# An eleventh table looked up by matmul in three of four supertiles, three row buffers instead of four, and a final layer by samples

## The chip, the cores and the metric

The kernel runs on one core of a Trainium2 chip. The metric is the device time in microseconds (us) of that core for one execution, the median over runs. The engines are named as in the profile: PE (TensorE matmul), PEld (its weight load), DVE (VectorE), ACT (ScalarE), POOL (GpSimd), SP (SyncE).

## The reference

A recommendation tower: for each of 2048 samples, 27 rows of 128 floats are looked up in 27 tables, all pairs of them are multiplied (351 dot products), 16 dense features are appended, and three layers follow.

```python
e = jnp.stack([tbl_0[ids[:, 0]], tbl_1[ids[:, 1]], ..., tbl_26[ids[:, 26]]], axis=1)   # 2048 x 27 x 128
z = _L0_rec_ref(e, 27)      # dot = einsum('bnd,bmd->bnm', e, e), the 351 pairs j < i of it
h = jnp.concatenate([z.reshape(2048, -1), dense_ctx], axis=1)
h = jnp.maximum(h @ W_top1 + b_top1, 0.0)      # 367 x 512
h = jnp.maximum(h @ W_top2 + b_top2, 0.0)      # 512 x 256
y = h @ W_top3                                 # 256 x 1
```

All is fp32. Eight tables have 1000 rows, ten have 1250, eight have 12500 and one has 125000.

## The kernel before

**Tiles.** A tile is 128 samples, a supertile (index n, 0 to 3) is four tiles (index t, 0 to 3). Tile (n, t) stands below for tile t of supertile n. The supertile function of each engine is written out for n = 0, a hardware loop (`Fori`) runs it for n = 1 and 2, and it is written out again for n = 3 (on DVE the loop also covers n = 3). POOL's program has no loop.

**Two ways of looking up.** Ten "hot" tables (the eight with 1000 rows and tables 26 and 20 with 1250) are held in SBUF, split into a high and a low part, `table_hi` and `table_lo`, in chunks of 125 rows: 84 chunks. For each supertile DVE writes for each chunk a one-hot matrix `onehot` (125 x 512 samples, line 388, a ring of 4 buffers), and PE multiplies it with the chunk of the high part and of the low part (lines 542 and 544), 168 matmuls of 512 columns, into one of two PSUM banks, `ps_hot`; ACT copies each table's result into `eT` (line 471). The other 17 tables are "cold": for each tile POOL issues 17 indirect DMAs (line 366), one for each table, that gather 128 rows into `rows[t]`. There are 4 such buffers, one for each tile of a supertile, and before it refills `rows[t]` POOL waits until all five groups of the tile that used it last have been transposed.

**PE's order in a supertile.** The 168 lookup matmuls; then for each tile: five groups of transposes of the cold rows (four groups of 4 rows and one of 1, line 554), between them the four parts of layer 1 (line 582) of the tile two back, then layer 2 (line 604) of the tile three back, then half of the dot products (line 570, first into `ps_hot`, then into `ps_dot`), layer 3 (line 625) of the tile three back, and the other half. Groups 0 to 2 (part 0, the first 12 rows) wait for one semaphore, the groups behind them (part 1, the last 5 rows) for a second. ACT and DVE copy the transposed groups in turn into `eT`. Layer 1 of a tile needs its dot products, which SP stores to DRAM and loads back in another layout (`zT`).

**Layer 3.** `w3` (128 x 1) is the stationary operand and `h2` (128 x 128) the moving one; the result is one row of 128 numbers, which ACT copies to SBUF (line 443) and stores (line 447).

**The start.** SP loads the ids of table 0 and then table 0, ACT's queue loads tables 1 and 3. ACT casts a table to its high part (line 424), DVE subtracts (line 375) for the low part, and then the lookup of that table can begin. The raw tables are staged in four places: the two `dots` buffers, `w2` and a buffer `raw` of its own.

Of the kernel before, what the change touches and what calls it, by code (L numbers as in the profile page):

```python
# [19 lines left out]
ST = 4  # L20
# [7 lines left out]
NH, NC = len(HOT), len(COLD)  # L28


CR = 125
CHUNKS = [TABLE_ROWS[f] // CR for f in HOT]
FROM = [sum(CHUNKS[:h]) for h in range(NH + 1)]
NCH = FROM[NH]
CH = max(CHUNKS)
# [29 lines left out]
PART_ROWS = [TG * BACK, NC - TG * BACK]  # L65
NI = 4
NO = 4
NB = 4
LAG1 = 2
# [3 lines left out]
assert ST == 4 and LAG1 < LAG2 < ST and NCH % NO == 0 and NH % 2 == 0  # L73
# [19 lines left out]
def dlrm_tower(nc, x):  # L93
# [4 lines left out]
    with ExitStack() as ctx:  # L98
# [6 lines left out]
        def sem(name):  # L105
# [6 lines left out]
        table_hi = sb("table_hi", [CR, NCH, P], f32r)  # L112
        table_lo = sb("table_lo", [CR, NCH, P], f32r)
# [14 lines left out]
        raw = sb("raw", [CR, CH * P])  # L128

        y = [raw[0:1, P * i:P * i + P] for i in range(2)]  # L130
# [3 lines left out]
                  w2[0:CR, :, :].rearrange("p c n -> p (c n)"), raw[:, :]]  # L134
        staging = [places[h % NB][:, 0:CHUNKS[h] * P].rearrange("p (c d) -> p c d", d=P) for h in range(NH)]
# [18 lines left out]
        raw_ready = [sem(f"raw_ready{h}") for h in range(NH)]  # L154
# [12 lines left out]
        onehot_used = sem("onehot_used")  # L167
        hot_read = [sem(f"hot_read{i}") for i in range(2)]
# [45 lines left out]
        def landed(n, part):  # L214
            return 16 * PART_ROWS[part] * (n + 1)

        def tr_pair(t, g):
            return (NG * t + g) % 2

        def bank_uses(n, t, g):  # L220
            return (NG * ST // 2) * n + (NG * t + g) // 2

        def banks_through(n, t, pair):
            return (NG * ST // 2) * n + (NG * (t + 1) + 1 - pair) // 2
# [10 lines left out]
        def in_table(table, h):  # L235
            return table[:, FROM[h]:FROM[h + 1]]
# [9 lines left out]
        def load_table(engine, h):  # L246
            of = x["hot"][h].rearrange("(p c) d -> p c d", p=CR)
            for at in (slice(0, CR0), slice(CR0, CR)):
                engine.dma_start(staging[h][at], of[at]).then_inc(raw_ready[h], 16)
# [21 lines left out]
        def _(sp):  # L271
# [8 lines left out]

            def load_weights():
                at = 0
# [9 lines left out]

                sp.wait_ge(lo_ready, max(range(2, NH, NB)) + 1)
# [3 lines left out]
            def supertile(n, first=False, final=False):  # L297
                for h in range(NI, NH):
                    if first:
                        sp.wait_ge(lo_ready, h - NB + 1)  # L300
# [34 lines left out]
            load_table(sp, 0)  # L335
# [3 lines left out]
            load_hot_ids(0, 3)  # L339
            sp.dma_start(cold_ids[:, ST:, :], x["cold_ids"][:, ST:, :]).then_inc(cold_ids_ready[1], 16)  # L340
# [9 lines left out]
        def _(pool):  # L350
# [8 lines left out]
            for k in range(NS * ST):  # L359
# [3 lines left out]
                if n:  # L363
                    pool.wait_ge(transposed[t], NG * n)
                for f in range(NC):
                    pool.indirect_dma_start(  # L366
                        out=rows[t][:, f, :], out_offset=None, in_=x["cold"][f][:, :],
                        in_offset=bass.IndirectOffsetOnAxis(ap=cold_ids[:, k, f:f + 1], axis=0),
                    ).then_inc(rows_ready[t][f // (TG * BACK)], 16)

        @block.vector
        def _(dve):
            def split_low(h):
                dve.wait_ge(hi_ready, h + 1)
                dve.tensor_tensor(in_table(table_lo, h), staging[h], in_table(table_hi, h), ALU.subtract)\
                   .then_inc(lo_ready, 1)

            def supertile(n, first=False):
                for h in range(NH):
# [3 lines left out]
                    for c in chunks(h):  # L383
                        if not (first and c < NO):
# [4 lines left out]
                                          ALU.is_equal).then_inc(onehot_ready, 1)  # L389
                for t in range(ST):  # L390
                    i = t % 2

                    for g in range(NG):
                        if tr_pair(t, g) == 1:
                            f = group(g)
                            dve.wait_ge(transposed[t], NG * n + g + 1)
# [16 lines left out]
            with dve.Fori(1, NS) as n:  # L413
                supertile(n)

# [5 lines left out]
        def _(act):  # L421
            def split_high(h):
                act.wait_ge(raw_ready[h], 32)
                act.copy(in_table(table_hi, h), staging[h]).then_inc(hi_ready, 1)
# [11 lines left out]
            def output(n, t, ending=False):  # L436
# [6 lines left out]
                act.copy(y[t % 2], ps_h2[0:1, M2, :]).then_inc(y_ready, 1)  # L443
# [56 lines left out]
            for h in range(NB):  # L500
                split_high(h)
# [204 lines left out]
```

## Time and profile before

| | us |
|---|---|
| runs | 393.64, 395.77, 495.08; median 395.77 |
| profiled execution | 392.75 |
| its span (first to last instruction) | 390.9 |
| PE busy | 343.9 (88%) |
| POOL busy | 278.1 (71%) |
| DVE busy | 204.3 (52%) |
| ACT busy | 117.9 (30%) |

The span is what the trace covers; 1.85 us of the profiled execution lie around it. PE's busy time counts overlapping matmuls once, and "busy" on POOL leaves out the 0.30 us between two gathers. The mean clock that was granted to TensorE was 0.983 of full speed.

### The profile page before, as it was taken

How to read it: one execution, taken by the hardware profiler on the slowest of the kernel's cores; microseconds unless marked ns; L12 is line 12 of the kernel's file. 1: busy time of each engine (PE TensorE's matmuls, PEld its weight loads, DVE VectorE, ACT ScalarE, POOL GpSimd, SP SyncE). 2: the span in 40 equal slices, each digit the busy share in tenths (PEclk: the TensorE clock that was granted, in tenths of full speed). 3: DMA queues.
4: the chain of work that ended last, by engine and by line, in shares of the span. 5: the costliest groups of instructions: out<-in, count | busy, mean ns of one | idle time of the engine just before them, and what ended most of it. 6: DMA issues, size and time to landing. Idle time of an engine off the chain costs nothing.

```text
span 390.9 us, 9654 instructions
## 1 busy us (share of the span) xinstructions
PE 343.9 (88%) x3696; PEld 299.3 (77%) x3696; DVE 204.3 (52%) x422; ACT 117.9 (30%) x188; POOL 278.1 (71%) x280
## 2 busy tenths in 40 slices
PE   0589988883999999997769999998999999998996
PEld 0466667773987889986758888988987889987885
DVE  0699993310299992321159995222288993221200
ACT  1454423320222324323203233332323233333222
POOL 4878787777778777777777777777777777777200
PEclk9999999997999999999969999999999999999999
DMA  7999822565358412455355422266467712344420
GB/s 208 247 211 244 228 63 55 112 144 127 84 113 173 102 49 56 94 137 126 110 98 161 116 71 54 58 135 124 106 131 141 163 47 55 82 99 97 83 40 19
DMA packets 70797, 44.60 MB, mean 114 GB/s; under 512 B 53138, under 2 KB 59666, under 8 KB 70756
## 3 DMA queue, kind: packets, MB, share of 16 engines
q1 hardware_dynamic: 60136, 24.89, 29.0%
q0 software_dynamic: 8704, 17.84, 18.6%
q10 hardware_dynamic: 1916, 1.28, 1.3%
q8 instruction: 32, 0.52, 0.6%
q14 instruction: 9, 0.07, 0.1%
HBM read 38.11 MB, written 5.87 MB: 113 GB/s over the span
## 4 chain that ended last, share of the span: by engine, by line
POOL 69%; issue 21%; PE 4%; DMA 4%; ACT 1%; ACTq 1%; POOLq 0%; SPq 0%
POOL rows L366 69%; DMA dots_scratch<-dots 1%; DMA cold_ids<-in_cold_ids 1%; DMA rows<-in_tbl,cold_ids 1%; PE ps_h L582 1%; DMA zT<-dots_scratch 1%; ACTq L257 1%; PE ps_hot L570 1%; PE ps_dot L570 0%; PE ps_h L604 0%; PE ps_hot L594 0%; PE ps_tr L554 0%; PE ps_tr L594 0%; POOLq L98 0%; PE ps_dot L613 0%
## 5 line engine op out<-in xcount | busy, mean ns | idle before, releaser
L366 POOL DMA_INDIRECT rows<-in_tbl,cold_ids x272 | 277.2, 1019 | 85.6 <-issue 82.6
L542 PE MATMUL ps_hot<-onehot,table_hi 125*128 125x512 f32 x336 | 135.2, 402 | 22.1 <-DVE onehot L388 18.7
L388 DVE TENSOR_SCALAR onehot<-hot_ids,row_number 125x512 fp32r<-125x512 int32 x336 | 147.8, 489 | 8.4 <-PE ps_hot L544 7.5
L544 PE MATMUL ps_hot<-onehot,table_lo 125*128 125x512 f32 x336 | 133.3, 397 | 0.0
L542 PEld LDWEIGHTS ps_hot<-onehot,table_hi 125*128 125x128 f32 x336 | 64.7, 193 | 40.7 <-issue 18.5
L471 ACT COPY eT<-ps_hot 128x512 f32<-128x512 f32 x40 | 45.9, 1148 | 116.7 <-PE ps_hot L544 116.7
L544 PEld LDWEIGHTS ps_hot<-onehot,table_lo 125*128 125x128 f32 x336 | 64.8, 193 | 13.2
L400 DVE COPY eT<-ps_tr 128x512 f32<-128x512 f32 (+1 forms) x40 | 25.2, 630 | 78.3 <-PE ps_tr L554 78.3
L554 PE MATMUL ps_tr<-ident,rows 128*128 128x128 f32 x272 | 44.3, 283 | 15.4 <-DMA rows<-in_tbl,cold_ids 13.2
L582 PE MATMUL ps_h<-zT,w 128*128 128x128 f32 x360 | 50.8, 281 | 2.6 <-DMA zT<-dots_scratch 2.0
L582 PEld LDWEIGHTS ps_h<-zT,w 128*128 128x128 f32 x360 | 45.9, 197 | 3.5 <-DMA zT<-dots_scratch 2.5
L554 PEld LDWEIGHTS ps_tr<-ident,rows 128*128 128x128 f32 x272 | 32.5, 145 | 18.6 <-DMA rows<-in_tbl,cold_ids 11.6
L463 ACT COPY eT<-ps_tr 128x512 f32<-128x512 f32 (+1 forms) x40 | 24.2, 605 | 55.7 <-PE ps_tr L554 52.5
L570 PE MATMUL ps_hot<-eT 128*64 128x54 f32 x1024 | 33.2, 221 | 2.4 <-ACT eT L463 2.4
L570 PEld LDWEIGHTS ps_hot<-eT 128*64 128x64 f32 x1024 | 31.2, 138 | 4.7 <-ACT eT L463 3.2
L570 PEld LDWEIGHTS ps_dot<-eT 128*64 128x64 f32 x1024 | 31.2, 138 | 2.8 <-issue 2.7
L570 PE MATMUL ps_dot<-eT 128*64 128x54 f32 x1024 | 33.1, 221 | 0.0
L211 DVE COPY dots<-ps_hot 128x432 f32<-128x432 f32 x16 | 9.7, 608 | 39.4 <-PE ps_hot L570 32.5
L604 PE MATMUL ps_h<-h,w 128*128 128x128 f32 x240 | 29.4, 276 | 0.4 <-ACT raw L443 0.4
L604 PEld LDWEIGHTS ps_h<-h,w 128*128 128x128 f32 x240 | 28.0, 192 | 0.8 <-ACT h L428 0.7
L211 DVE COPY dots<-ps_dot 128x432 f32<-128x432 f32 x16 | 9.7, 608 | 31.1 <-PE ps_dot L570 27.2
L433 ACT ACTIVATE h<-ps_h,b 128x128 f32<-128x128 f32 x30 | 9.4, 364 | 29.4 <-PE ps_h L604 25.8
(34 smaller groups left out, 82.5 us busy)
## 6 DMA issues: line engine op xcount, KB each, us to landing
hot_ids<-in_hot_ids SPq DMA_DIRECT2D x40, 256.0 KB
dots_scratch<-dots SPq DMA_DIRECT2D x62, 87.8 KB
rows<-in_tbl,cold_ids POOLq DMA_INDIRECT x272, 2.7
zT<-dots_scratch SPq DMA_DIRECT2D x47, 58.5 KB
dots<-in_tbl SPq DMA_DIRECT2D x3, 448.0 KB
dots<-in_tbl SPq DMA_DIRECT2D x2, 560.0 KB
w<-in_tbl SPq DMA_DIRECT2D x2, 448.0 KB
w<-in_w SPq DMA_DIRECT2D x1, 512.0 KB, 10.7
```

Of the source, the lines that this page charges most:

```text
L211: return copy(dots[i][:, :, BS * k:BS * k + BS], of)
L366: pool.indirect_dma_start(out=rows[t][:, f, :], out_offset=None, in_=x["cold"][f][:, :], in_offset=bass.IndirectOffsetOnAxis(ap=cold_ids[: ...
L388: dve.tensor_scalar(onehot[:, c % NO, :], hot_ids[h % NI][0:CR, :], row, None, ALU.is_equal).then_inc(onehot_ready, 1)
L400: dve.tensor_copy(eT[:, i, :, at:at + len(f)], ps_tr[1][:, 0:len(f), :].rearrange("d f s -> d s f"))\
L463: act.copy(eT[:, t % 2, :, at:at + len(f)], ps_tr[0][:, 0:len(f), :].rearrange("d f s -> d s f")).then_inc(tr_read[0], 1)
L471: act.copy(eT[:, :, :, NC + h:NC + h + NH + 1:NH], ps_hot[h % 2][:, :].rearrange("d (a b s) -> d b s a", a=2, b=2))\
L542: pe.matmul(ps_hot[h % 2][:, :], table_hi[:, c, :], onehot[:, c % NO, :], start=(c == FROM[h]), stop=False)
L544: pe.matmul(ps_hot[h % 2][:, :], table_lo[:, c, :], onehot[:, c % NO, :], start=False, stop=(c == FROM[h + 1] - 1)).then_inc(onehot_used, 1)
L554: last = pe.transpose(ps_tr[pair][:, f - TG * g, :], rows[t][:, f, :], ident[:, :])
L570: last = pe.matmul(banks[k][SC * c:SC * c + SC, WN * g:WN * g + WN], own[:, column0(t):column0(t) + SC], e, start=True, stop=True)
L582: last = pe.matmul(ps_h1[:, m, :], w1[0:k, c, m * P:(m + 1) * P], zT[i][0:k, c, :], start=(c == 0), stop=(c == KC - 1))
L604: last = pe.matmul(ps_h2[:, m, :], w2[:, c, m * P:(m + 1) * P], h1[:, c, :], start=(c == 0), stop=(c == M1 - 1))
```

## The change

Table 18 (1250 rows, 10 chunks) becomes an eleventh resident table. In supertiles 0 to 2 it is looked up by matmul, two tiles (256 samples) at a time: `half_lookup(n, 0)` behind the ten tables' lookups, `half_lookup(n, 1)` behind tile (n, 1). Each is 20 matmuls of 256 columns; DVE writes 10 half one-hots for it into the halves of the same ring of 4 buffers, and ACT copies the result with `half_out`. In supertile 3 the table is gathered by POOL as before. So POOL issues 16 gathers per tile in supertiles 0 to 2 and 17 in supertile 3, 260 instead of 272, and PE has four groups of 4 transposes per tile (16 instead of 17) in the first three supertiles.

The row buffers become three, `ROWS_IN = [0, 1, 2, 0]`: tiles 0 and 3 of a supertile share buffer 0. POOL now waits before each group of four gathers for that group's transposes of the tile that used the buffer last.

Table 0 is loaded in two halves, the first on ACT's queue ahead of tables 1 and 3, the second on SP's, each with its own cast and subtraction. The staging place `raw` goes and `w1` takes its part, so `w1`, `w2`, `w3` and `b2` are loaded after the eleventh table has been split.

In layer 3 `h2` becomes the stationary operand and `w3` the moving one (one column), the result stands on 128 partitions, and it is stored as 128 pieces of 4 bytes. DVE's loop now covers n = 1 and 2 only and its last supertile is written out.

```diff
+HALF = 18
-COLD = [f for f in range(NF) if f not in HOT]
+COLD = [f for f in range(NF) if f not in HOT and f != HALF] + [HALF]
+TABLES = HOT + [HALF]
+NX = CHUNKS[NH]
+NGX = (NC - 1) // TG
+ROWS_IN = [0, 1, 2, 0]
+PLACE = [h % NB for h in range(NH)] + [3]
+BEFORE = [max([g for g in range(h) if PLACE[g] == PLACE[h]], default=-1) for h in range(NT)]
...
-        rows = [sb(f"rows{t}", [P, NC, P]) for t in range(ST)]
+        rows = [sb(f"rows{i}", [P, NC, P]) for i in range(max(ROWS_IN) + 1)]
+        half_ids = sb("half_ids", [P, ST * P], i32)
-        y = [raw[0:1, P * i:P * i + P] for i in range(2)]
+        y = [results[:, i:i + 1] for i in range(2)]
-                  w2[0:CR, :, :].rearrange("p c n -> p (c n)"), raw[:, :]]
+                  w2[0:CR, :, :].rearrange("p c n -> p (c n)"), w1[0:CR, :, :].rearrange("p c n -> p (c n)")]
...
@@ sync
             def load_weights():
+                sp.wait_ge(lo_ready, splits(NH))
...
                 if first:
+                    sp.wait_ge(lo_ready, splits(BEFORE[NH]))
+                    load_table(sp, NH)
                     load_weights()
...
+                    if not final and t == 2:
+                        wait(half_onehot_ready, halves(n, 2))
+                        load_half_ids(n + 1)
...
-            load_table(sp, 0)
+            load_table(sp, 0, 1)
...
@@ gpsimd
-                if n:
-                    pool.wait_ge(transposed[t], NG * n)
-                for f in range(NC):
+                n0, t0 = max([(m, u) for m in range(NS) for u in range(ST) if ROWS_IN[u] == ROWS_IN[t] and (m, u) < (n, t)],
+                             default=(-1, 0))
+                for f in range(NC if final else NC - 1):
+                    g = f // TG
+                    if f % TG == 0 and n0 >= 0 and g < groups(n0 == NS - 1):
+                        pool.wait_ge(transposed[t0], NGX * n0 + g + 1)
@@ vector
+            def half_onehots(n, c, pairs):
+                dve.wait_ge(half_ids_ready, 16 * (n + 1))
+                for j in pairs:
+                    if c == 0 and j < NO:
+                        dve.wait_ge(onehot_used, NCH * n + NCH - NO + j + 1)
+                    elif j >= NO:
+                        dve.wait_ge(half_onehot_used, halves(n, c) + 2 * (j - NO + 1))
+                    elif j == 0:
+                        dve.wait_ge(half_onehot_used, halves(n, c))
+                    for b in range(2):
+                        k = 2 * j + b
+                        row = row_number[0:CR, KINDS.index(CHUNKS[NH]), k:k + 1]
+                        dve.tensor_scalar(onehot[:, j % NO, 2 * P * b:2 * P * b + 2 * P],
+                                          half_ids[0:CR, 2 * P * c:2 * P * c + 2 * P], row, None, ALU.is_equal)\
+                           .then_inc(half_onehot_ready, 1)
...
+                if first:
+                    split_low(NH)
+                if not final:
+                    half_onehots(n, 0, range(NX // 2))
...
+                    if not final and t == 1:
+                        half_onehots(n, 1, range(NO))
                     dve.wait_ge(dots_stored[i], STORED * uses(n, t))
...
+                    if not final and t == 1:
+                        half_onehots(n, 1, range(NO, NX // 2))
@@ scalar
+            def half_out(n, c):
+                act.wait_ge(half_onehot_used, halves(n, c) + NX)
...
+                act.copy(eT[:, :, :, at], ps_hot[0][:, 0:2 * P].rearrange("d (i s) -> d i s", i=2)).then_inc(half_read, 1)
...
-                act.copy(y[t % 2], ps_h2[0:1, M2, :]).then_inc(y_ready, 1)
+                act.copy(y[t % 2], ps_h2[:, M2, 0:1]).then_inc(y_ready, 1)
...
+            load_table(act, 0, 0)
             load_table(act, 1)
             load_table(act, 3)
...
@@ tensor
+            def half_lookup(n, c, first):
+                if c == 0:
+                    pe.wait_ge(hot_read[0], hot_uses(n, NH))
...
+                else:
+                    pe.wait_ge(dot_read[0], 2 * tile(n, 1) + 1)
+                for k in range(NX):
+                    j, b = k // 2, k % 2
+                    pe.wait_ge(half_onehot_ready, halves(n, c) + k + 1)
+                    of = onehot[:, j % NO, 2 * P * b:2 * P * b + 2 * P]
+                    pe.matmul(ps_hot[0][:, 0:2 * P], table_hi[:, FROM[NH] + k, :], of, start=(k == 0), stop=False)
+                    pe.matmul(ps_hot[0][:, 0:2 * P], table_lo[:, FROM[NH] + k, :], of, start=False, stop=(k == NX - 1))\
+                      .then_inc(half_onehot_used, 1)
...
-                    last = pe.matmul(ps_h2[0:1, M2, :], w3[:, m:m + 1], h2[:, m, :],
+                    last = pe.matmul(ps_h2[:, M2, 0:1], h2[:, m, :], w3[:, m:m + 1],
...
             def supertile(n, first=False, final=False):
                 lookups(n, first)
+                if not final:
+                    half_lookup(n, 0, first)
                 for t in range(ST):
...
                     products(n, t, 1, first, final)
+                    if not final and t == 1:
+                        half_lookup(n, 1, first)
```

## Rows read from the trace of the kernel before

**Rows 1.** The page: busy time of each engine (us, share, count), and the chain by engine.

```profile
PE 343.9 (88%) x3696; PEld 299.3 (77%) x3696; DVE 204.3 (52%) x422; ACT 117.9 (30%) x188; POOL 278.1 (71%) x280
...
POOL 69%; issue 21%; PE 4%; DMA 4%; ACT 1%; ACTq 1%; POOLq 0%; SPq 0%
```

**Rows 2.** Groups by shape: count | busy us, mean ns of one | idle before, releasers.

```profile
L388 DVE TENSOR_SCALAR onehot<-hot_ids,row_number 125x512 fp32r<-125x512 int32 x336 | 147.8, 489 | 8.4 <-PE ps_hot L544 7.5 <-DMA hot_ids<-in_hot_ids 0.8
...
L542 PE MATMUL ps_hot<-onehot,table_hi 125*128 125x512 f32 x336 | 135.2, 402 | 22.1 <-DVE onehot L388 18.7 <-issue 3.3
...
L604 PEld LDWEIGHTS ps_h<-h,w 128*128 128x128 f32 x240 | 28.0, 192 | 0.8 <-ACT h L428 0.7
...
L625 PE MATMUL ps_h<-h,w 128*1 128x128 f32 x64 | 9.7, 271 | 1.2 <-ACT h L433 1.0
...
L625 PEld LDWEIGHTS ps_h<-h,w 128*1 128x1 f32 x64 | 3.9, 82 | 3.8 <-ACT h L433 1.7 <-ACT h L527 0.4
```

**Rows 3.** Timeline of POOL: start us, us, line, operation [idle before]. Gathers 60, 63, 205, 267, 272.

```profile
87.21 0.94 POOL L366 DMA_INDIRECT rows<-in_tbl,cold_ids  x1 [0.30 <-issue]
...
90.96 0.94 POOL L366 DMA_INDIRECT rows<-in_tbl,cold_ids  x1 [0.30 <-issue]
...
275.77 0.94 POOL L366 DMA_INDIRECT rows<-in_tbl,cold_ids  x1 [0.30 <-issue]
...
357.34 0.94 POOL L366 DMA_INDIRECT rows<-in_tbl,cold_ids  x1 [0.30 <-issue]
...
363.58 0.94 POOL L366 DMA_INDIRECT rows<-in_tbl,cold_ids  x1 [0.30 <-issue]
```

**Rows 4.** Timeline of PE, columns as in rows 3: supertile 0.

```profile
13.74 0.77 PE L542 MATMUL ps_hot<-onehot,table_hi 125*128 125x512 f32 x1 [13.74 <-DVE onehot L388]
...
85.72 2.08 PE L570 MATMUL ps_dot<-eT 128*64 128x54 f32 x64
...
94.08 1.12 PE L554 MATMUL ps_tr<-ident,rows 128*128 128x128 f32 x4 [6.28 <-DMA rows<-in_tbl,cold_ids]
...
100.20 0.66 PE L554 MATMUL ps_tr<-ident,rows 128*128 128x128 f32 x4
```

**Rows 5.** Timeline of PE: supertiles 1 and 2, lookups, waits, and tile (2, 3).

```profile
108.14 0.50 PE L542 MATMUL ps_hot<-onehot,table_hi 125*128 125x512 f32 x1 [0.17 <-DVE onehot L388]
...
146.78 0.60 PE L554 MATMUL ps_tr<-ident,rows 128*128 128x128 f32 x4
...
169.85 0.94 PE L582 MATMUL ps_h<-zT,w 128*128 128x128 f32 x6 [0.41 <-DMA zT<-dots_scratch]
...
183.19 0.66 PE L554 MATMUL ps_tr<-ident,rows 128*128 128x128 f32 x4 [2.63 <-DMA rows<-in_tbl,cold_ids]
...
188.98 0.65 PE L554 MATMUL ps_tr<-ident,rows 128*128 128x128 f32 x4 [2.25 <-DMA rows<-in_tbl,cold_ids]
...
199.90 0.79 PE L542 MATMUL ps_hot<-onehot,table_hi 125*128 125x512 f32 x1 [3.16 <-issue]
...
265.02 0.94 PE L582 MATMUL ps_h<-zT,w 128*128 128x128 f32 x6 [1.63 <-DMA zT<-dots_scratch]
...
275.65 0.66 PE L554 MATMUL ps_tr<-ident,rows 128*128 128x128 f32 x4
```

**Rows 6.** Timeline of PE: tile (3, 3), groups 0 and 3.

```profile
360.93 0.66 PE L554 MATMUL ps_tr<-ident,rows 128*128 128x128 f32 x4 [1.20 <-DMA rows<-in_tbl,cold_ids]
...
367.19 0.71 PE L554 MATMUL ps_tr<-ident,rows 128*128 128x128 f32 x5
```

**Rows 7.** Stretches: from:to, length, busy us (xcount) of PE, PEld, DVE, ACT, POOL; PEclk, DMA, GB/s.

```profile
94.00:100.00 6.00, 5.92 (x29) 5.92 (x30) 1.19 (x2) 0.65 (x1) 4.48 (x6) 0.53 0.56 140
...
199.90:205.20 5.30, 5.30 (x13) 4.14 (x14) 2.46 (x5) 0.00 (x0) 4.05 (x5) 0.50 0.63 114
```

**Rows 8.** Timeline of the DMA queues: SP's load of b2, ACT's last store of y.

```profile
42.18 1.43 SPq L291 DMA_DIRECT2D b<-in_b  x1
...
389.29 0.22 ACTq L447 DMA_DIRECT2D out_y<-raw  x1
```

More of the change, by code:

```diff
@@ L153, in dlrm_tower @@
         hot_ids_ready = [sem(f"hot_ids_ready{i}") for i in range(NI)]
-        raw_ready = [sem(f"raw_ready{h}") for h in range(NH)]
+        raw_ready = [sem(f"raw_ready{h}") for h in range(NT)]
+        first_ready = [sem(f"first_ready{part}") for part in range(2)]
         w1_ready = sem("w1_ready")
@@ L211, in copy_products, with landed, groups, tr_pair @@
             return copy(dots[i][:, :, BS * k:BS * k + BS], of)
[L214 to L224, printed above, removed]
+        def landed(n, part, final):
+            return 16 * (PART_ROWS[part] * (n + 1) + (final and part == 1))
+        def groups(final):
+            return NG if final else NGX
+        def tr_pair(t, g, final):
+            return (groups(final) * t + g) % 2
+        def bank_uses(n, t, g, final):
+            return (NGX * ST // 2) * n + (groups(final) * t + g) // 2
+        def banks_through(n, t, pair, final):
+            return (NGX * ST // 2) * n + (groups(final) * (t + 1) + 1 - pair) // 2
         def hot_uses(n, h):
@@ L378, in supertile, with split_low @@
[L378 removed]
+            def split_low(h, part=0):
+                a, b = part_of(h, part)
+                dve.wait_ge(hi_ready, splits(h, part))
+                dve.tensor_tensor(in_table(table_lo, h, part), staging[h][:, a:b], in_table(table_hi, h, part),
+                                  ALU.subtract).then_inc(lo_ready, 1)
+            def half_onehots(n, c, pairs):
[13 more added lines that the diff above has]
+                           .then_inc(half_onehot_ready, 1)
@@ L379, in supertile @@
+            def supertile(n, first=False, final=False):
+                if not first:
+                    dve.wait_ge(half_onehot_used, halves(n, 0))
                 for h in range(NH):
@@ L475, in supertile @@
                         split_high(h + NB)
+                    if first and h == BEFORE[NH]:
+                        split_high(NH)
+                if not final:
+                    half_out(n, 0)
                 for t in range(ST):
                     end = final and t == ST - 1
-                    own = [g for g in range(NG) if tr_pair(t, g) == 0]
+                    own = [g for g in range(groups(final)) if tr_pair(t, g, final) == 0]
                     for g in own:
@@ L630, in supertile @@
                 lookups(n, first)
+                if not final:
+                    half_lookup(n, 0, first)
                 for t in range(ST):
                     end = final and t == ST - 1
-                    for g in range(NG):
+                    for g in range(groups(final)):
                         if end and g == BACK:
@@ L640, in supertile @@
                             layer1(*behind(n, t, LAG1), g - 1)
-                        transposes(n, t, g)
+                        transposes(n, t, g, final)
+                    if not final and not (first and t <= LAG1):
+                        layer1(*behind(n, t, LAG1), M1 - 1)
                     if not (first and t < LAG2 or end):
@@ L654, in supertile @@
                         layer3(*behind(n, t, LAG2))
-                    products(n, t, 1, first)
+                    products(n, t, 1, first, final)
+                    if not final and t == 1:
+                        half_lookup(n, 1, first)
             pe.wait_ge(ident_ready, 1)
```

115 lines of the change are left out of this document (74 added, 41 removed).

## The prediction

> **What bounds the kernel now.** I read the page first, then the chain of work, then the timelines of POOL and PE side by side. By busy time PE leads (88% against POOL's 71%), but the chain of what ended last is POOL for 69% and the fixed 0.30 us between two gathers for most of the 21% "issue" [rows 1]. So two engines are near the limit together. POOL starts a gather every 1.25 us where DVE is quiet and slower elsewhere: from gather 60 at 87.21 to gather 272 at 363.58 it is 276.37/212 = 1.304 us each, and it never waits for a buffer [rows 3]. PE is the engine that waits, but little. The reader should see where: 6.28 us for tile (0, 3) [rows 4]; 2.63 and 2.25 us for tile (1, 3), nothing at (2, 3) [rows 5]; 1.20 us for (3, 3) [rows 6]. That is 12.4 us in all, and it is the whole slack that PE has against POOL. A change that takes gathers from POOL and gives matmuls to PE can gain only as far as this slack goes.
>
> **POOL's part.** Twelve gathers fewer, at 1.25 to 1.30 us, are 15.0 to 15.6 us. If nothing else ended a wait, that would be the gain.
>
> **PE's part.** Each half lookup is 20 matmuls of 256 columns. The trace has only 512 columns: from 108.14 to 146.78, 168 matmuls take 38.64 us, 0.230 each [rows 5]. Below, half the columns cost half, 2.3 us for 20; above, they cost as much as 512 columns, 4.6 us. Weight loads here seem hidden (the next one was over in good time at 0.230 a matmul), so the lower end is nearer; with a hand-over from DVE like the 0.17 us at 108.14 [rows 5] I take 2.5 us. There are six. DVE's ten half one-hots cost at most 10 x 0.489 = 4.9 us [rows 2], at least half of that, 2.4; eight of them fit the ring ahead of PE, so DVE's time lies beside the end of the lookups or beside layers 1 and 2. Without that cover a half lookup would take up to 4.9 us.
>
> The Trainium skill speaks against this price: "TensorE: Matmul & The Clock Gate", in "The mechanism", says that weight loads overlap with running matmuls only when their row group differs, and its section on LDWEIGHTS gives columns/1.2 ns, 107 ns for 128. As an estimate from that page a matmul of 256 columns would take 107 + 107 = 214 ns and a half lookup 4.3 us instead of 2.5. By the same rule one of 512 columns would take 320 ns; the trace has 230, so it disagrees.
>
> Removed from PE, per tile: one transpose (a group of 5 takes 0.71 us, one of 4 takes 0.66 [rows 6]; I take 0.1) and the 128 moving columns of layer 3. Layer 3 is 64 matmuls in 16 tiles, four each, 9.7 us busy, 0.15 us each [rows 2]. Their weight load grows from 82 to 192 ns [rows 2], which takes back part. Bounds: four matmuls shrink from 0.6 us to 0.3, or stay; I take 0.2. Together 0.3 us a tile.
>
> **The start.** PE begins at 13.74 because table 0 is late [rows 4]. With half a table to land, cast and subtract I expect PE to begin some 4 to 6 us earlier. It buys almost nothing: PE is free at 85.72 + 2.08 = 87.8 and then idles 6.28 us for tile (0, 3) [rows 4]. That idle time also covers the two half lookups of supertile 0 (5.0 us) and the eleventh table's split (about 1 us). The late `w1` and `w2` are wanted at layer 1 of tile 0, some 20 us after they are now asked for; SP's queue holds the load of `b2` for 1.43 us [rows 8] at a time when no dot products are stored. I cost these at nothing; if the weights were late by x, the same idle time would cover them first.
>
> **Three buffers.** POOL may gather into tile (n+1, 0) only when PE has transposed group 0 of tile (n, 3), the last tile of a supertile. Queued behind that wait are all of POOL's gathers, and for those waits PE one supertile later. This couples the two engines once per supertile: whoever is late there sets the time. The other waits are met: (n, 3) follows (n, 0), which PE transposes 10 to 20 gathers earlier.
>
> **The sum, along the path.**
> 1. Supertile 0: part 0 of tile (0, 3) is complete at gather 60 instead of 63: 87.21 instead of 90.96, 3.75 us earlier [rows 3], so PE starts it at 90.3 instead of 94.08. PE is there by 87.8 - 5 + 5.0 + 1 - 0.9, about 88, or some us sooner where groups no longer wait for rows in the tiles before. POOL still sets this point. I leave the stretch behind it as slow as it was (clock 0.53 from 94 to 100 [rows 7]); at full clock gather 64, landed at 87.21 + 4 x 1.25 + 3.1 = 95.3, would set group 3 instead of 100.20 - 3.75 = 96.45 [rows 4], at most 1.2 us to gain.
> 2. PE begins supertile 1 at 108.14 - 3.75 - 0.3 = 104.1.
> 3. To tile (1, 3) it needed 183.19 - 2.63 - 108.14 = 72.4 us without its wait [rows 5]. Add two half lookups, 5.0; take off 3 tiles' 0.3 and the 0.41 us for `zT` at 169.85 [rows 5] (2.5 us more now pass before that point): 76.1. PE arrives at 180.2. POOL would have part 0 there: gather 124 at 87.21 + 64 x 1.304 = 170.7, landed 3.1 us later. PE no longer waits; POOL does, until 180.2 + 0.7 = 180.9, where it would have come to gather 129 at 177.2.
> 4. To tile (2, 3) it took 275.65 - 183.19 = 92.5 [rows 5]. Take off the waits 2.25 and 1.63 and 4 x 0.3, add 5.0: 92.4. PE arrives at 272.6. POOL, from 180.9, has gather 192 out by about 264 and stands still for some 9 us.
> 5. Gather 193, the first of supertile 3, starts at 272.6 + 0.7 = 273.3; the same gather (205) started at 275.77 [rows 3]. From here the work is the same 68 gathers and the same tail: 2.5 us ahead. The last store of y is issued in 0.22 us now; with 128 pieces it costs between that and the 1.43 us of the 4-byte pieces of `b2` [rows 8]. I take +0.4, and -0.3 for the last layer 3: +0.1.
>
> So the gain is 2.4 us, not 15: the 12 gathers free POOL, and 13 of the 15 us turn into POOL waiting for a row buffer. On the scale of the profiled execution that is 392.75 - 2.4 = 390.3. The two runs close to it are 0.9 and 3.0 us above it; I add 1.2 and forecast **391.5 us**.
>
> **Rivals.**
> - *TensorE's clock falls before the last tile.* After the idle times of 6.28 and 3.16 us the granted clock was 0.53 and 0.50, the 1.2 GHz level [rows 4, 5, 7]; after 2.63 us the four transposes still took 0.66 us, full speed [rows 5]. At tile (3, 3) PE now idles 1.20 us [rows 6]. In my schedule it gets there 0.7 + 4 x 0.3 us earlier relative to POOL: about 3.1 us, just between. If the clock falls for 5.3 us as at 199.90 [rows 7], half of that, 2.7 us, is lost and the gain is gone: 394.2.
> - *The full gain.* PE's 2.5 us pieces disappear in gaps that I do not see, or PE's tiles become shorter by far more than 0.3 us. Then POOL alone sets the end, 15 us less, with the store's 0.4: 391.5 + 2.4 - 14.6 = 379.3. Against it: in supertile 2 PE has no gap for rows at all.
> - *The gap at PE's loop.* Before supertile 2 PE idles 3.16 us for nothing that the profile shows ("issue") and then runs 5.3 us at 1.2 GHz [rows 5, 7]. A longer loop body might end it otherwise. Without both, 3.16 + 2.5 = 5.7 us less: 385.8. Nothing in the change aims at it.
> - *Costly half lookups (the other side).* If 256 columns cost as much as 512, or DVE's 4.9 us sets the pace, the four half lookups behind step 2 cost 2.1 to 2.4 us more each: 400 to 401. It becomes slower than before, 395.77, when one costs over 3.6 us, and slower by over 2% only past 5.6 us. The skill's rule from above would end here, 4 x 1.8 = 7.2 us up, 398.7, as an estimate from its page.
> - *The change does not do what it says.* POOL might not issue earlier at all; excluded, since 12 gathers are gone from its program.
>
> **How the numbers follow.** Forecast 0.46, clock before the last tile 0.19, full gain 0.12, loop gap gone 0.07, costly half lookups 0.16 (half of it past 2%, with other costs on top). The range reaches from below the loop-gap case to the dear half lookups, 384.5 to 400.5, and leaves out the full gain and the worst of the last case, 0.18. The forecast's own range is 388 to 395 (half lookups of 2.3 to 3.2 us, layer 3 by its bounds, the 1.2 us of step 1). A measurement of this kernel tells about 2% from no change, 7.9 us: faster means under 387.9, slower over 403.7. Faster: 0.12 + 0.07 and 0.02 of the forecast, 0.21. Slower: 0.08. Within: 0.71.
>
> **What would show it.** POOL idle before gather 193 by some 9 us and before gather 129 by 3 to 4, released by PE's transposes; no wait for rows in PE's timeline at tiles (1, 3) and (2, 3); a wait of 2 to 5 us left before tile (0, 3); half lookups of 2.5 us; supertiles of PE about 5 us longer. PE's share of the chain should jump from 4% to over a third. The prediction is wrong if POOL shows no idle time before gather 193 (then the gain is larger), or if matmuls of 256 columns stand over 0.15 us apart (then it is a loss).

## The result and the profile after

The changed kernel takes 479.47 us (median of 10 runs, 474.81 to 486.33) against 393.4 us for the kernel before: 1.217 times the time, 95% interval 1.213 to 1.222. The forecast was 391.5 us with no measurable change; that was wrong by 88 us. The profiled execution took 482.62 us, its span is 480.9. Ratios compare undisturbed executions alone, and this profiled one stands 0.7% above the median of its kernel.

The page after: busy time, two rows of the 40 slices, queues 1, 0 and 10 (packets, MB, share of 16 engines), the chain by engine, and POOL's group of gathers.

```profile
PE 385.8 (80%) x3804; PEld 340.8 (71%) x3804; DVE 224.6 (47%) x478; ACT 119.4 (25%) x190; POOL 268.6 (56%) x268
...
POOL 6877777777777760347777770057777775000000
PEclk9999899999799988878999998795979998699596
...
q1 hardware_dynamic: 60866, 26.32, 32.8%
q0 software_dynamic: 8320, 17.06, 19.0%
q10 hardware_dynamic: 4342, 1.53, 2.1%
...
PE 60%; DMA 11%; SPq 11%; issue 10%; DVE 4%; ACT 2%; ACTq 0%; DVEq 0%
...
L421 POOL DMA_INDIRECT rows<-in_tbl,cold_ids x260 | 267.7, 1030 | 135.2 <-issue 77.1 <-PE ps_tr L675 55.9 <-DMA cold_ids<-in_cold_ids 2.1
```

Against [rows 1] POOL's share of the chain (69%) is gone. PE has 60% in its place instead of 4, SP's queue 11% instead of 0, transfers 11% instead of 4. PE's busy time grew by 42 us, where six half lookups of 2.4 us are 14; the rest goes with a slower clock (the mean fell from 0.983 to 0.904) between gaps. POOL stands still for 55.9 us for PE's transposes. So PE is late, but not because it has too much to do.

What is late can be read where SP stores the dot products, four stores for a tile. The timeline of SP's queue after: start us, us, line, operation. The four take 3.4 us at 94.67. Of the twelve groups of four from 106 on, ten take 6.5 to 10.3 us.

```profile
94.67 3.37 SPq L297 DMA_DIRECT2D dots_scratch<-dots  x4
...
106.96 8.86 SPq L297 DMA_DIRECT2D dots_scratch<-dots  x4
...
166.94 8.96 SPq L297 DMA_DIRECT2D dots_scratch<-dots  x4
...
183.16 3.39 SPq L297 DMA_DIRECT2D dots_scratch<-dots  x4
...
199.65 8.14 SPq L297 DMA_DIRECT2D dots_scratch<-dots  x4
```

What happened between the first and the second row stands in ACT's timeline after: the first store of y. The second and third, and the last of all, follow.

```profile
106.36 0.38 ACTq L541 DMA_DIRECT2D out_y<-results  x1
...
166.47 0.40 ACTq L541 DMA_DIRECT2D out_y<-results  x1
...
185.48 0.35 ACTq L541 DMA_DIRECT2D out_y<-results  x1
...
472.52 0.34 ACTq L541 DMA_DIRECT2D out_y<-results  x1
```

The groups at 106.96 and 166.94 start 0.6 and 0.5 us behind a store of y and are slow. The one at 183.16 starts 16.7 us behind one and is not. The other exception does not fit so well: the group at 430.73 starts 0.6 us behind a store of y and takes 3.28 us. The last store of y shows its own price, since nothing else is left to transfer: from its start at 472.52 to the end of the span, 480.9, are 8.4 us. In the kernel before it is 1.6 us (389.29 [rows 8] to 390.9).

And on PE's timeline after, what is late there: layer 1 of the tile two back needs `zT`, which SP loads only when the stores have landed.

```profile
193.92 0.44 PE L693 MATMUL ps_dot<-eT 128*64 128x54 f32 x7
195.77 1.90 PE L693 MATMUL ps_dot<-eT 128*64 128x54 f32 x57 [1.42 <-issue]
197.60 0.66 PE L675 MATMUL ps_tr<-ident,rows 128*128 128x128 f32 x4
206.54 1.62 PE L705 MATMUL ps_h<-zT,w 128*128 128x128 f32 x6 [8.28 <-issue]
207.96 1.06 PE L675 MATMUL ps_tr<-ident,rows 128*128 128x128 f32 x4
...
303.09 1.65 PE L705 MATMUL ps_h<-zT,w 128*128 128x128 f32 x6 [6.66 <-DMA zT<-dots_scratch]
```

PE idles 8.28 us before layer 1 at 206.54, and after it four transposes take 1.06 us instead of 0.60, the level of 1.2 GHz. For this gap the profile names nothing that ended it ("issue"); at the same place of a later tile, 303.09, it names the load of `zT`. So `zT` is the likely cause at 206.54, not a shown one. PE also stops where its program has nothing to wait for: 1.42 us after 7 of 64 dot products above. In all 8.4 us of its idle time, in 11 gaps, stand before or among dot products with nothing named that ended them; the kernel before has no such gap. Instructions that come late would do this; no run shows it directly.

Transfers are slow on every queue. The queues of the changed kernel from 166 to 176 us, right behind a store of y (packets, MB, share of 16 engines' time):

```profile
q1 hardware_dynamic: 1305, 0.17, 54.1%
q0 software_dynamic: 143, 0.30, 36.4%
q8 instruction: 1, 0.02, 2.9%
q10 hardware_dynamic: 144, 0.00, 0.8%
```

and the kernel before from 158 to 168 us, the stores of the same tile, with an ids load and the loads of `zT` behind them:

```profile
q1 hardware_dynamic: 3160, 0.68, 32.2%
q0 software_dynamic: 253, 0.52, 21.9%
q8 instruction: 1, 0.02, 0.6%
q10 hardware_dynamic: 2, 0.00, 0.0%
```

A share of 1% is 1.6 us of engine time here (16 engines, 10 us). A packet of the gathers (q0) took 0.41 us on the mean instead of 0.14, one of SP's queue (q1) 0.066 instead of 0.016, though of another mix, and the one fetch of instructions (q8) 4.6 us instead of 1.0. The 144 packets of y's queue (q10) took only 0.8% themselves. They harm others; their own row looks harmless.

### The profile page after: what moved, and what is told of

It reads as the page before. It is cut to its first block, busy times and chain, and to the rows that moved or that the text cites. A ratio compares the mean times of both kernels' runs of the same rounds, so it can differ in the third digit from the quotient of the medians.

```text
span 480.9 us, 9901 instructions
## 1 busy us (share of the span) xinstructions
PE 385.8 (80%) x3804; PEld 340.8 (71%) x3804; DVE 224.6 (47%) x478; ACT 119.4 (25%) x190; POOL 268.6 (56%) x268
## 4 chain that ended last, share of the span: by engine, by line
PE 60%; DMA 11%; SPq 11%; issue 10%; DVE 4%; ACT 2%; ACTq 0%; DVEq 0%
PE ps_hot L647 10%; PE ps_hot L649 10%; PE ps_h L705 9%; PE ps_dot L693 8%; SPq L297 7%; PE ps_hot L693 7%; PE ps_tr L675 5%; PE ps_h L727 5%; DMA dots<-in_tbl 5%; DVE onehot L465 4%; DMA zT<-dots_scratch 3%; DMA hot_ids<-in_hot_ids 2%; SPq L303 2%; PE ps_hot L664 2%; PE ps_h L748 1%
## 5 line engine op out<-in xcount | busy, mean ns | idle before, releaser
L421 POOL DMA_INDIRECT rows<-in_tbl,cold_ids x260 | 267.7, 1030 | 135.2 <-issue 77.1
L647 PE MATMUL ps_hot<-onehot,table_hi 125*128 125x512 f32 x336 | 141.0, 420 | 30.6 <-DVE onehot L465 22.3
L649 PE MATMUL ps_hot<-onehot,table_lo 125*128 125x512 f32 x336 | 138.8, 413 | 0.0
L647 PEld LDWEIGHTS ps_hot<-onehot,table_hi 125*128 125x128 f32 x336 | 68.1, 203 | 51.2 <-issue 21.1
L705 PE MATMUL ps_h<-zT,w 128*128 128x128 f32 x360 | 55.4, 299 | 33.2 <-issue 26.5
L649 PEld LDWEIGHTS ps_hot<-onehot,table_lo 125*128 125x128 f32 x336 | 68.1, 203 | 14.4
L705 PEld LDWEIGHTS ps_h<-zT,w 128*128 128x128 f32 x360 | 50.2, 213 | 34.3 <-issue 27.3
L693 PE MATMUL ps_dot<-eT 128*64 128x54 f32 x1024 | 40.8, 238 | 4.5 <-issue 4.2
L693 PEld LDWEIGHTS ps_dot<-eT 128*64 128x64 f32 x1024 | 37.4, 153 | 6.1 <-issue 5.6
L447 DVE TENSOR_SCALAR onehot<-half_ids,row_number 125x256 fp32r<-125x256 int32 x60 | 18.3, 375 | 5.2 <-PE ps_hot L665 5.2
```

The costliest lines, as they stand in the source:

```text
L421: pool.indirect_dma_start(out=rows[ROWS_IN[t]][:, f, :], out_offset=None, in_=x["cold"][f][:, :], in_offset=bass.IndirectOffsetOnAxis(ap=c ...
L647: pe.matmul(ps_hot[h % 2][:, :], table_hi[:, c, :], onehot[:, c % NO, :], start=(c == FROM[h]), stop=False)
L649: pe.matmul(ps_hot[h % 2][:, :], table_lo[:, c, :], onehot[:, c % NO, :], start=False, stop=(c == FROM[h + 1] - 1)).then_inc(onehot_used, 1)
L693: last = pe.matmul(banks[k][SC * c:SC * c + SC, WN * g:WN * g + WN], own[:, column0(t):column0(t) + SC], e, start=True, stop=True)
L705: last = pe.matmul(ps_h1[:, m, :], w1[0:k, c, m * P:(m + 1) * P], zT[i][0:k, c, :], start=(c == 0), stop=(c == KC - 1))
```

## The experiments

Theory 1 after this reading: the store of y as 128 pieces of 4 bytes holds up all transfers behind it. Theory 2: the coupling of PE and POOL by three row buffers makes the loss. All ratios are against the kernel before on the same chip (medians of it there: 391.94 us for experiments 1 to 4, 394.72 for 5 and 6, 394.61 for 7 to 9).

### 1. The changed kernel with layer 3 as before

```diff
-        results = sb("results", [P, 2])
-        y = [results[:, i:i + 1] for i in range(2)]
+        results = sb("results", [1, 2 * P])
+        y = [results[:, P * i:P * i + P] for i in range(2)]
...
-                act.copy(y[t % 2], ps_h2[:, M2, 0:1]).then_inc(y_ready, 1)
+                act.copy(y[t % 2], ps_h2[0:1, M2, :]).then_inc(y_ready, 1)
...
-                act.dma_start(x["y"][bass.ds(tile(n, t) * P, P), :], y[t % 2])\
+                act.dma_start(x["y"][bass.ds(tile(n, t) * P, P), :].rearrange("s o -> o s"), y[t % 2])\
...
-                    last = pe.matmul(ps_h2[:, M2, 0:1], h2[:, m, :], w3[:, m:m + 1],
+                    last = pe.matmul(ps_h2[0:1, M2, :], w3[:, m:m + 1], h2[:, m, :],
```

> The changed kernel with layer 3, its copy and its store as they were before (w3 stationary, one row of 512 bytes stored per tile). Theory 1, the store: the 128 pieces of 4 bytes that the store of y now consists of hold up the transfers behind them, first of all the stores of the dot products (8.96 us in SP's queue at 166.94 where the kernel before has 3.53), and with them everything that waits for DMA. Then this kernel is free of the loss and my schedule holds for the rest: 386 to 394 us, POOL idle some 9 us before gather 193. Theory 2, the coupling: the three row buffers and the half lookups make PE and POOL wait for one another, and the slow transfers are a consequence; then it stays at 465 to 480 us. Theory 3, half and half: 420 to 450.

Measured: 391.55 us, ratio 0.9992 (0.9951 to 1.0034). All of the loss is gone with this one part, and what is left of the change is worth nothing that can be measured. PE is busy for 355.5 us at a mean clock of 0.987: of the 42 us more, 30 went with the store. Here the schedule of the prediction can be read. The chain of this kernel, and from POOL's timeline the only two gathers that wait for a buffer, and the last:

```profile
PE 48%; POOL 34%; issue 11%; DMA 4%; ACT 1%; ACTq 1%; DVE 0%; POOLq 0%; DVEq 0%; SPq 0%
...
179.94 0.94 POOL L421 DMA_INDIRECT rows<-in_tbl,cold_ids  x1 [2.35 <-PE ps_tr L675]
...
273.67 0.94 POOL L421 DMA_INDIRECT rows<-in_tbl,cold_ids  x1 [10.68 <-PE ps_tr L675]
...
361.15 0.94 POOL L421 DMA_INDIRECT rows<-in_tbl,cold_ids  x1 [0.30 <-issue]
```

They are gathers 129, 193 and 260. Gather 193 starts 2.1 us before its counterpart in [rows 3]. PE's timeline of the same kernel: tile (0, 3), its groups 0 and 3, tiles (1, 3) and (2, 3), the loop's turn between, tile (3, 3):

```profile
90.54 0.66 PE L675 MATMUL ps_tr<-ident,rows 128*128 128x128 f32 x4 [2.51 <-DMA rows<-in_tbl,cold_ids]
...
95.43 0.66 PE L675 MATMUL ps_tr<-ident,rows 128*128 128x128 f32 x4 [1.34 <-DMA rows<-in_tbl,cold_ids]
...
179.00 0.66 PE L675 MATMUL ps_tr<-ident,rows 128*128 128x128 f32 x4
...
195.25 0.79 PE L647 MATMUL ps_hot<-onehot,table_hi 125*128 125x512 f32 x1 [5.26 <-issue]
...
272.74 0.66 PE L675 MATMUL ps_tr<-ident,rows 128*128 128x128 f32 x4
...
358.58 0.66 PE L675 MATMUL ps_tr<-ident,rows 128*128 128x128 f32 x4 [1.86 <-DMA rows<-in_tbl,cold_ids]
```

### 2. The kernel before with layer 3 by samples alone

The same lines the other way round, in the kernel before.

> The kernel before with layer 3 by samples alone (h2 stationary, result on 128 partitions, stored as 128 pieces of 4 bytes). Theory 1: this one edit carries nearly the whole loss, 460 to 485 us. Theory 2: within 2% of the kernel before, 386 to 401. Theory 3: 420 to 440.

Measured: 466.72 us, ratio 1.188 (1.177 to 1.199). One edit makes 75 of the 86 us by which the changed kernel is slower than the one before, in a kernel with four row buffers and no half lookups. Theory 2 falls as the cause. The other 11 us come only where the store meets the rest of the change; experiments 1 and 6 show that they go with the store, and no run splits them further. SP's timeline of this kernel has the same slow stores:

```profile
169.13 8.80 SPq L258 DMA_DIRECT2D dots_scratch<-dots  x4
```

75 us over 16 stores of y are 4.7 us each on the mean. The last one, alone on the DMA engines, takes 7.7 us from its start at 455.68 to the end of the span at 463.4.

### 3. The matmul form or the store

On top of experiment 2, the store takes one row of `ident` in place of the 128 results. The kernel leaves out the store of y.

```diff
-                act.dma_start(x["y"][bass.ds(tile(n, t) * P, P), :], y[t % 2])\
+                act.dma_start(x["y"][bass.ds(tile(n, t) * P, P), :].rearrange("s o -> o s"), ident[0:1, :])\
```

> As before_samples, but the store of each tile takes one row of 512 bytes from another tensor in SBUF, so the output isn't y; matmul and copy stay by samples. It splits the edit into its matmul form and its store. Theory 1 (the store's pieces): 388 to 394 us, the kernel before less up to 0.2 us a tile. Rival: it is the matmul with one moving column and its exposed weight load, or ACT's copy of 128 x 1; then it stays near before_samples.

Measured: 393.23 us, ratio 1.0021 (0.9995 to 1.0048). The matmul with one moving column and ACT's copy cost nothing that can be measured. The store is the cause. Whether the form saves time on PE can't be seen in this kernel, where POOL sets the end.

### 4. The pieces' size or their distance

On top of experiment 2, the pieces go 512 bytes apart into another DRAM tensor, `far`. This kernel too leaves out the store of y.

```diff
+        far = nc.dram_tensor("far", (BATCH, P), fp32, kind="Internal").ap()
...
-                act.dma_start(x["y"][bass.ds(tile(n, t) * P, P), :], y[t % 2])\
+                act.dma_start(far[bass.ds(tile(n, t) * P, P), 0:1], y[t % 2], allow_slow_non_contiguous=True)\
```

> As before_samples, but the 128 pieces of 4 bytes of each tile go to an internal DRAM tensor, 512 bytes apart, instead of side by side into one stretch of 512 bytes of the output; the output isn't y. If the harm comes from 128 writes into the same few lines of DRAM (each writes a part of a line that another is just writing), it is gone: 388 to 400 us. If it comes from the number of pieces below some size, it stays: 460 to 485.

Measured: 392.63 us, ratio 1.0008 (0.9978 to 1.0038). The same 128 pieces of 4 bytes, further apart and in another tensor, and the loss is gone. Neither the size of a piece nor their number makes it alone. The edit changes two things, the distance and the tensor; experiment 5 keeps the new tensor. SP's timeline of this kernel is back to the old time, and its page still counts as many small packets in queue 10 as in experiment 2 (4188):

```profile
159.86 3.52 SPq L259 DMA_DIRECT2D dots_scratch<-dots  x4
```

```profile
q10 hardware_dynamic: 4188, 1.28, 1.6%
```

### 5. Pieces 16 and 64 bytes apart

The second dimension of `far` is 4 and 16 instead of 128.

> before_samples with the 128 pieces of 4 bytes 16 bytes apart in an internal DRAM tensor (4 bytes apart: 466.7 us, 512 bytes apart: 392.6); the output isn't y. If the harm grows with the number of pieces that fall into one stretch of 64 bytes (16 pieces at 4 bytes apart, 4 here), it is a quarter of 75 us: 405 to 415. If it needs all pieces in one stretch of 512 bytes, 392. If any sharing of a line is as bad, 465.

> The same with 64 bytes between the pieces. If the unit that writes collide in is 64 bytes or smaller, no two pieces share one: 391 to 395 us. If it is 256 or 512 bytes, 4 to 8 pieces still share one: 400 to 430.

The last column is the time from the start of the last store of y to the end of the span, in the profiled execution. Two runs each were made at 16 and at 64 bytes.

| distance of the pieces, bytes | us | ratio (95%) | last store, us |
|---|---|---|---|
| 4 (the output itself) | 466.72 | 1.188 (1.177 to 1.199) | 7.7 |
| 16 | 409.05 | 1.037 (1.026 to 1.048) | 2.4 |
| 64 | 398.5 | 1.010 (1.001 to 1.020) | 2.0 |
| 512 | 392.63 | 1.001 (0.998 to 1.004) | 1.9 |

Four stores of dot products in SP's timeline, at 16 and then at 64 bytes:

```profile
161.56 4.24 SPq L259 DMA_DIRECT2D dots_scratch<-dots  x4
```

```profile
158.50 3.50 SPq L259 DMA_DIRECT2D dots_scratch<-dots  x4
```

The harm at 16 bytes is a fifth of that at 4 (3.7% of 18.8%); 409.05 lies in the range for a harm that grows with the pieces in a stretch of 64 bytes. At 64 bytes 1.0% is left (0.1 to 2.0), between my two ranges; both direct signs, the last store and the stores of dot products, are those of 512 bytes, so little or nothing is left there. From 16 to 512 bytes only the distance changes, and the harm falls with it. From 4 to 16 the tensor changes as well. No run wrote pieces 4 bytes apart into an internal tensor, so a part of that step may belong to the output tensor. A harm that falls with the distance is what writes colliding in one short stretch of DRAM would give; that it is such a collision, and of which unit, was only argued from the distances, not shown.

### 6. The changed kernel with its pieces 512 bytes apart

The edit of experiment 4 in the changed kernel.

> The changed kernel as it is, layer 3 by samples, but the pieces of y go 512 bytes apart into an internal DRAM tensor, so the output isn't y. If adjacency of the pieces is the whole cause in the changed kernel too, it falls from 479 us to that of after_rows, 389 to 393. If pieces of 4 bytes cost something of their own beside the other edits, it stays above 395. Layer 3 itself: its four records a tile took 0.61 us in the changed kernel and 0.60 in after_rows, so the 0.2 us a tile that I counted on aren't there.

Measured: 395.07 us, ratio 1.0006 (0.9965 to 1.0046). In microseconds it stands at the edge of what I had written, 395, but the kernel before takes 394.72 on this chip and not 391.94, so the ratio decides. With the pieces apart, in the other tensor, the whole loss goes in the changed kernel too, 86 of 86 us within the interval.

### 7. What the rest of the change was worth: the loop's turn

With the store out of the way, two waits remained in experiment 1 that the prediction had named: the gap at PE's loop and POOL's 10.68 us. First the loop, written out in the kernel of experiment 1 and in the kernel before:

```diff
-            with pe.Fori(1, NS - 1) as n:
-                supertile(n)
+            for n in range(1, NS - 1):
+                supertile(n)
```

> after_rows (391.55 us) with PE's loop over supertiles 1 and 2 written out; nothing else. In after_rows PE idles 5.26 us for nothing that the profile shows where the loop turns (before 195.25) and then runs some 5 us at 1.2 GHz. If this is the price of the loop's turn and PE is on the path there, the whole of it is won: 391.5 - 5.3 - 2.5 = about 384. If PE isn't on the path at that point (rival: POOL's gathers set the end all the same), nothing is won: 390 to 392.

> The kernel before with PE's loop written out, nothing else. There PE has the same gap (3.16 us before 199.90), but in the chain that ends last POOL's gathers lead. By my reading the gain is 0 to 1 us (391 to 392): gather 272 starts when it did. If PE sets the end there too, 386.

Measured: 387.98 us, ratio 0.9871 (0.9791 to 0.9951), for the first, and 394.1 us, ratio 1.0015 (0.9968 to 1.0063), for the second. The gap is the loop's: PE begins supertile 2 after 0.75 us instead of 5.26, at full clock. In the changed kernel PE is on the path there, and 4.0 us are won (span 385.6 instead of 389.6) where I had expected 7.8. Most of what is missing was lost before the loop: in this execution PE waited 3.86 us for the rows of tile (0, 3), the clock fell (four transposes in 1.12 us), and supertile 1 began at 105.97 instead of 103.25. PE's timeline of this kernel, tile (0, 3) and the begin of supertiles 1 and 2:

```profile
92.00 1.12 PE L675 MATMUL ps_tr<-ident,rows 128*128 128x128 f32 x4 [3.86 <-DMA rows<-in_tbl,cold_ids]
...
105.97 0.47 PE L647 MATMUL ps_hot<-onehot,table_hi 125*128 125x512 f32 x1 [0.26 <-DVE onehot L465]
...
193.72 0.47 PE L647 MATMUL ps_hot<-onehot,table_hi 125*128 125x512 f32 x1 [0.75 <-DVE onehot L465]
```

In the kernel before it is worth nothing, as the timeline of PE in that kernel shows:

```profile
198.66 0.47 PE L542 MATMUL ps_hot<-onehot,table_hi 125*128 125x512 f32 x1 [0.40 <-DVE onehot L388]
...
277.76 0.66 PE L554 MATMUL ps_tr<-ident,rows 128*128 128x128 f32 x4 [2.19 <-DMA rows<-in_tbl,cold_ids]
```

The time saved at 198 is spent waiting for rows: the 2.19 us before 277.76 are new, and the wait at tile (3, 3) is 1.63 us instead of 1.20. POOL is the bound there.

### 8. The row buffers in turn

On top of experiment 7, tile k of all 16 uses buffer k mod 3 (the three places where the buffer is chosen):

```diff
-                    last = pe.transpose(ps_tr[pair][:, f - TG * g, :], rows[ROWS_IN[t]][:, f, :], ident[:, :])
+                    last = pe.transpose(ps_tr[pair][:, f - TG * g, :], rows[tile(n, t) % 3][:, f, :], ident[:, :])
...
-                n0, t0 = max([(m, u) for m in range(NS) for u in range(ST) if ROWS_IN[u] == ROWS_IN[t] and (m, u) < (n, t)],
+                n0, t0 = max([(m, u) for m in range(NS) for u in range(ST) if tile(m, u) % 3 == k % 3 and (m, u) < (n, t)],
...
-                        out=rows[ROWS_IN[t]][:, f, :], out_offset=None, in_=x["cold"][f][:, :],
+                        out=rows[k % 3][:, f, :], out_offset=None, in_=x["cold"][f][:, :],
```

> rows_unrolled with the three row buffers taken in turn by tile number (tile k in buffer k mod 3) in place of tile 3 sharing buffer 0 with tiles 0 of this and the next supertile. POOL may then gather tile (n+1, 0) as soon as tile (n, 1) is transposed, two tiles earlier. Coupling theory: the 10.68 us that POOL stood still before gather 193 go, POOL finishes some 10 us earlier, PE no longer waits for rows at tile (3, 3), and PE sets the end: 376 to 381. Rival: PE already sets everything, so the buffers' order is worth nothing beyond rows_unrolled: within 1 us of it.

Measured: 386.39 us, ratio 0.9833 (0.9764 to 0.9903), faster than the kernel before by 1 to 2.4%. It is the fastest median of the study, but its interval overlaps that of experiment 7 (0.9791 to 0.9951), so the turn of the buffers alone is not shown to win anything. The last gather of this kernel, and PE at the begin of supertile 1 and at tile (3, 3):

```profile
349.54 0.94 POOL L421 DMA_INDIRECT rows<-in_tbl,cold_ids  x1 [0.30 <-issue]
```

```profile
103.52 0.47 PE L647 MATMUL ps_hot<-onehot,table_hi 125*128 125x512 f32 x1
...
353.15 0.66 PE L675 MATMUL ps_tr<-ident,rows 128*128 128x128 f32 x4
```

POOL never waits for a buffer and is done 11.6 us earlier than in experiment 1 (9.3 earlier than in 7). PE no longer waits for rows at (3, 3), and the chain of this kernel is 62% PE, 18% POOL. But the span is only 2.8 us shorter than in experiment 7 (382.8 instead of 385.6), and supertile 1 already began 2.45 us earlier (103.52 instead of 105.97), at the end of a stretch in which PE reads the same buffers in both kernels. So most of the 2.8 us is the luck of the wait at tile (0, 3), not the turn of the buffers. Of POOL's 9.3 us next to nothing is seen in the time: PE is the bound now. The time was not my 376 to 381; it lies 1.6 us from experiment 7, near what I had written for the rival.

### 9. The early start taken back

```diff
-            load_table(act, 0, 0)
             load_table(act, 1)
             load_table(act, 3)
+            load_table(act, 0, 0)
```

in the kernel of experiment 1. The edit also moves tables 1 and 3 ahead of table 0.

> after_rows with the first half of table 0 loaded behind tables 1 and 3 on ACT's queue instead of ahead of them, so PE begins at about 14 instead of 6.79. My step: the early start buys nothing, as PE waits for rows at tile (0, 3) anyway (2.51 us in after_rows) and the tables behind come no sooner: within 2 us of after_rows, 391 to 394. Rival: the early start is worth what it moves, 6 to 7 us: 398.

Measured: 395.06 us, ratio 1.0029 (0.9985 to 1.0073) against 0.9992 (0.9951 to 1.0034) with the early start. PE begins at 14.07 instead of 6.79, and its span is 393.2 against 389.6. So 7.3 us of early start are worth between 1.5 us (the ratios, whose intervals overlap) and 3.6 us (the two traces): not nothing, and far from all. PE no longer waits for rows at group 0 of tile (0, 3), so its idle time there covered a part of the 7.3 us, as the prediction said, but not the rest.

## Why the prediction was wrong

**The step that failed** is the price of the store of y, "I take +0.4", in step 5 of the sum. The runs showed 75 us for 16 such stores in the kernel before, 4.7 us each, and 86 us in the changed one. The step had two faults. The price was the time in the issuing queue, between 0.22 us and the 1.43 us of the load of `b2` [rows 8]. That load reads 4-byte pieces from DRAM; the store writes them to DRAM, side by side. In its own queue the store indeed takes 0.34 us. What it costs is its landing and what it does to other transfers, 4.7 us each time, and no row of before held anything like it. And it was counted once, at the tail, where the kernel has 16 of them, 15 with the stores of dot products, the gathers and PE's instructions on the same DMA engines. Even for the one at the tail that was counted the price was wrong: from its start to the end of the span are 8.4 us against 1.6 before, +6.8 and not +0.4. The chain of rivals had no case for it either; "with 128 pieces" stood in the text and no price on the other side of it.

**The range** ended at 400.5 because its upper bound came from matmuls alone. A bound from both sides was given for DMA issue time, not for landing and not for contention.

**Most of the rest held**, by experiment 1, where this one part is undone. The forecast's column is for the whole change:

| step | forecast | measured |
|---|---|---|
| PE starts tile (0, 3) | 90.3, after a wait of 2 to 5 | 90.54, after 2.51 |
| PE begins supertile 1 | 104.1 | 103.25 |
| PE at tile (1, 3) | 180.2 | 179.00 |
| gather 129 | 180.9, POOL idle 3.7 | 179.94, idle 2.35 |
| PE at tile (2, 3) | 272.6 | 272.74 |
| gather 193 | 273.3, idle some 9 | 273.67, idle 10.68 |
| PE's share of the chain | over a third | 48% |
| median | 391.5 | 391.55 |

The agreement of the medians is luck. The forecast was a gain of 2.4 us, with 1.2 us put on top for the spread of the runs before; experiment 1 measured 0.3 us against the kernel before of its own chip, and its interval (0.9951 to 1.0034) ends at a gain of 1.9. Two errors also cancel in part. The gap at the loop grew from 3.16 us [rows 5] to 5.26, which I had held fixed, and layer 3's 0.2 us a tile is not in this kernel. Against them supertile 0 was 0.9 us faster, since the clock did not fall behind tile (0, 3).

**Half lookups** take 2.39 us (20 matmuls, 152.95 to 155.34 in the changed kernel), 0.12 us a matmul: half the columns, half the price. My 2.5 was right, and the rule of the Trainium skill ("TensorE: Matmul & The Clock Gate", "The mechanism"), by which each load of weights would stand in front of its matmul, disagrees with the trace here as at 512 columns. PE's timeline of the changed kernel, the first matmul of a half lookup, what follows the last, and layer 3:

```profile
152.95 0.28 PE L664 MATMUL ps_hot<-onehot,table_hi 125*128 125x256 f32 x1
...
155.34 0.60 PE L675 MATMUL ps_tr<-ident,rows 128*128 128x128 f32 x4
...
163.66 0.61 PE L748 MATMUL ps_h<-w,h 128*128 128x1 f32 x4
```

**Layer 3 by samples** was to save 0.2 us a tile on PE. It saved nothing: its four records take 0.61 us in the changed kernel and 0.60 in experiment 1.

**The clock before the last tile.** In experiment 1 PE waits 1.86 us for rows, less than the 3.1 of that rival, and the clock fell all the same (0.57 from 359 to 363). It cost about 1 us, not 2.7.

**"It buys almost nothing"**, on the early start, was too strong (experiment 9). The idle time at tile (0, 3) that was to cover it is only 3.85 us wide (2.51 and 1.34).

**The full gain** was rightly refused: 12 gathers are 15 us of POOL, and POOL gave 13.0 us of them back waiting for buffers. Experiment 8 frees those, and hardly any of it is seen in the time, because PE had no slack left.

**Two slips in the working** change nothing above. The rows that PE waited for before were 13.2 us and not 12.4, since a wait of 0.88 us for tile (0, 2) is left out. And the chance outside the range is 0.20 by the prediction's own numbers (0.12 and 0.08), not 0.18.

## What to carry to other kernels

Price a store by what it writes, not by its row in the queue: one value per partition, side by side in DRAM, slowed every queue of this core for microseconds, while its own packets looked idle. Keep such a result as one row (a 1 x N matmul output) or give the pieces distance (64 bytes were enough here within 2%). Where an edit is said to be a matter of layout and ends in a DMA, count how often it runs and what shares the DMA engines with it before it is taken for small. And a helper engine that is relieved gives the time back at the next shared buffer unless the buffer's turn is moved too, and even then the kernel gains only as far as the other engine has slack.

## What the runs showed of the hardware

- 128 writes of 4 bytes into 512 adjacent bytes of DRAM cost the kernel before 4.7 us each time, and the last such store, with no other transfer beside it, took 7.7 us to the end of the span in experiment 2 and 8.4 in the changed kernel, where a row took 1.6. In an internal tensor 16 bytes apart they cost 0.9 us (3.7% of 394.7 over 16), 64 bytes apart 0.2 us (0.0 to 0.5), 512 bytes apart nothing that can be measured. The Trainium skill ("DMA: Bandwidth & Descriptors", "Specifications") says that transfers below 512 bytes are done as read-modify-write. The trace agrees that small writes can be dear, but the pieces 512 bytes apart are just as small and free here; what decided was where they go, from 16 bytes on their distance alone.
- At the turn of PE's hardware loop PE idles 3.16 us in the kernel before [rows 5] and 5.26 in experiment 1, whose loop body is longer, and then the clock is at the 1.2 GHz level for a while (0.62 from 195.2 to 200.2). Written out, PE idles 0.40 and 0.75 us there, for DVE, and the clock stays up.
- The granted clock fell after an idle time of 1.86 us in experiment 1 (tile (3, 3)) and not after 2.63 in the kernel before [rows 5]. The length of the last gap alone doesn't tell it.
